# First attention of a four-stage transformer kernel: heads packed in row tiles of 32 rows, and zero matmuls in the waits

## What was changed

The heads lie in four row tiles of 32 rows, and each head has its own rows: 6 rows of its own split terms, a row for its maximum, 6 rows of the head before with minus signs, and a row for that head's maximum. A product takes only the 32 rows of one head, so GpSimd's key copies go (`own_keys`, `early_keys`); in their place DMAs fill the rows once, by way of a buffer in HBM. The score step works on two neighbouring heads in two different row tiles. A score bank gets its mask once, for head 0, and is then moved from head to head through all 32; the exponent banks get it in one key half of each four heads. The maxima of four heads go to their rows in three DMAs instead of one. All heads share one output bank with 24 rows in each column tile (before: two chunks of sixteen heads with 12 rows), and there are 24 exponential buffers instead of 16, with separate ones for the last four heads. `keep_busy` issues matmuls of zeros (bf16, 128 x 512) whose output nobody reads: 40 ahead of the last top-k's mask, some at the first steps of the heads, two at each of two divide steps, and 22 or 24 ahead of the transposes that begin each of the later stages.

```diff
...
+        k.filler, k.filler_made = sb(ctx, "filler", [P, 512], BF16), signal("filler_made")
...
+def keep_busy(k, bank, times):
+
+    k.pe.wait_ge(k.filler_made, 1)
+    for _ in range(times):
+        k.nc.tensor.matmul(k.ps[:, bank, :], k.ident_bf[:, :], k.filler[:, :], start=True, stop=True)
+
+
...
-CHUNK = 16
-CHUNKS_A = HA // CHUNK
-TURN_FIRST = (0, 4, 8, 12, 16, 20, 24, 28)
-LAST_TURN = TURN_FIRST[-1]
+ROW_TILES = 4
+TURN = 4
+STEPS = HA // ROW_TILES
+LAST_TURN = HA - TURN
 LAG_A = 3
-EARLY_KEYS = 6
-
-
-def turn_of(n):
-
-    turn = sum(first <= n for first in TURN_FIRST) - 1
-    first = TURN_FIRST[turn]
-    return turn, first, (*TURN_FIRST, HA)[turn + 1] - first
+STACKED = 16 * (4 + 12 * ROW_TILES)
+
+
+def place_of(n):
+
+    return 32 * (n % ROW_TILES), n // ROW_TILES
 
...
 def order_of_attention_a():
 
 
-    order = [("own_keys", n) for n in range(EARLY_KEYS, 10)] + [("values",)] + [("own_keys", n) for n in range(10, HA)]
-    maxima = [("scores", n, pair) for n in range(HA) for pair in range(2)]
-    order += [maxima.pop(0)] + [("top", NT - 1, i) for i in range(8)]
+    maxima = [("scores", i, pair) for i in range(HA + 1) for pair in range(2)]
+    order = [("values",), maxima.pop(0), ("busy", 5, 40)] + [("top", NT - 1, i) for i in range(8)]
     for t in range(NT):
-        order += [maxima.pop(0), ("turn", t)]
-    exps = [(n, keys) for turn, first in enumerate(TURN_FIRST[:-1]) for keys in range(2)
-            for n in range(first, TURN_FIRST[turn + 1])]
+        order += [maxima.pop(0), ("turn", t), ("busy", 5, 2)]
+    exps = [(n, keys) for turn in range(LAST_TURN // TURN) for keys in keys_in_turn(turn)
+            for n in range(TURN * turn, TURN * turn + TURN)]
 
     def next_maxima():
         if maxima:
             order.append(maxima.pop(0))
-            for first, end in zip(TURN_FIRST, TURN_FIRST[1:]):
-                if order[-1] == ("scores", end, 1):
-                    order.append(("place", first, end))
+            i, pair = order[-1][1:]
+            if pair == 1 and i > TURN and i % TURN == 1:
+                order.append(("place", i - 1 - TURN))
+            elif (i, pair) == (HA, 1):
+                order.append(("place", LAST_TURN))
 
     weighted = []
-    for i, (n, keys) in enumerate(exps):
-        while n in TURN_FIRST and ("place", n, n + turn_of(n)[2]) not in order[:-LAG_A]:
+    for n, keys in exps:
+        while n % TURN == 0 and ("place", n) not in order[:-LAG_A]:
             next_maxima()
+            if n == 0:
+                order.append(("busy", 5, 2))
         order.append(("exp", n, keys, 0))
-        if i % 2 == 0:
-            if weighted:
-                order.append(weighted.pop(0))
-            else:
-                next_maxima()
-        else:
-            next_maxima()
-            next_maxima()
+        next_maxima()
         order.append(("exp", n, keys, 1))
-        if n % 4 == 3:
-            weighted += [("weighted", n // 4, keys, j) for j in range(2)]
-    assert not maxima
-    order.append(("place", LAST_TURN, HA))
-    for n in range(LAST_TURN, HA):
-        for keys in range(2):
+        if weighted and n % 2:
+            order.append(weighted.pop(0))
+        if n % TURN == TURN - 1:
+            weighted += [("weighted", n // TURN, keys, j) for j in range(2)]
+    while maxima:
+        next_maxima()
+    for keys in range(2):
+        for n in range(LAST_TURN, HA):
             order.append(("last_exp", n, keys))
             if weighted:
                 order.append(weighted.pop(0))
-        if n % 4 == 3:
-            weighted += [("weighted", n // 4, keys, j) for keys in range(2) for j in range(2)]
+        weighted += [("weighted", LAST_TURN // TURN, keys, j) for j in range(2)]
     return order + weighted + finish_steps()
+
+
+def keys_in_turn(turn):
+
+    return (1, 0) if turn % 2 else (0, 1)
 
...
 def finish_steps():
     for t in range(NT + 2):
         if t < NT:
             steps.append(("divide", t))
+            if 1 <= t < NT - 1:
+                steps.append(("busy", 6, 2))
         if 1 <= t <= NT:
...
-    nc.gpsimd.memset(a.qs[96:STACK, :, :].bitcast(F32), 0.0).then_inc(k.pool_setup, 1)
-    pool.wait_ge(k.pool_setup, 6)
-    nc.gpsimd.memset(a.ks[96:STACK, :, :], 1.0).then_inc(k.pool_setup, 1)
+    nc.gpsimd.memset(a.qs[:, :, :].bitcast(F32), 0.0).then_inc(k.pool_setup, 1)
+    nc.gpsimd.memset(a.ks[:, :, :].bitcast(F32), -1.0).then_inc(k.pool_setup, 1)
+
+    Q_HIGH, Q_LOW, K_HIGH, K_LOW, MINUS = 0, 1, 2, 3, 2
+    terms = nc.dram_tensor("qk_terms", (6, KA, S), F32).ap()
+    k_minus, ones = p.z[KA:2 * KA, 0:2, :], p.z[0:ROW_TILES * STEPS, 2, :]
+
+    pool.wait_ge(k.pool_setup, STACKS_EDGED)
+    nc.gpsimd.memset(k.filler[:, :], 0.0).then_inc(k.filler_made, 1)
+    pool.wait_ge(k.filler_made, 1)
...
-        elif kind == "early_keys":
-            n, = at
-            pool.wait_ge(p.stacked, 16 * 12)
-            pool.wait_ge(a.own_step_made, 1)
-            pool.wait_ge(p.sim_made, NT - 1)
-            pool.wait_ge(a.own_keys_made, n)
-            nc.gpsimd.tensor_scalar(a.early_keys[:, n, :], a.ks[:, n // CHUNK, :], a.own_step[:, n:n + 1], None,
-                                    ALU.mult).then_inc(a.own_keys_made, 1)
...
...
             sp.wait_ge(p.qk_split, 1)
-            for u in range(2):
-                for t, (q_src, k_src) in enumerate(((p.qk_hi, p.qk_hi), (p.qk_lo, p.qk_hi), (p.qk_hi, p.qk_lo))):
-                    for dst, src, first in ((a.qs, q_src, 0), (a.ks, k_src, KA)):
-                        at_u = first + 32 * u
-                        nc.sync.dma_start(dst[32 * t:32 * t + 32, u, :].bitcast(F32),
-                                          src[at_u:at_u + 32, :].bitcast(F32)).then_inc(p.stacked, 16)
+            for i, part in enumerate((p.qk_hi, p.qk_lo)):
+                nc.sync.dma_start(terms[i], part[0:KA, :].bitcast(F32)).then_inc(p.terms_sent, 16)
+                nc.sync.dma_start(terms[2 + i], part[KA:2 * KA, :].bitcast(F32)).then_inc(p.terms_sent, 16)
+            sp.wait_ge(p.minus_made, 3)
+            for i in range(2):
+                nc.sync.dma_start(terms[4 + i], k_minus[:, i, :]).then_inc(p.terms_sent, 16)
+            sp.wait_ge(k.pool_setup, STACKS_EDGED)
+            for r in range(ROW_TILES):
+                nc.sync.dma_start(a.ks[32 * r + OWN_MAX:32 * r + OWN_MAX + 1, :, :].bitcast(F32),
+                                  ones[STEPS * r:STEPS * r + STEPS, :]).then_inc(p.stacked, 16)
+            sp.wait_ge(p.terms_sent, 16 * 6)
+            of_tile = terms.rearrange("i (s r e) c -> i r e s c", r=ROW_TILES, e=2)
+            for r in range(ROW_TILES):
+                for t, (q, key) in enumerate(((Q_HIGH, K_HIGH), (Q_LOW, K_HIGH), (Q_HIGH, K_LOW))):
+                    own, before = 32 * r + 2 * t, 32 * r + BEFORE + 2 * t
+                    late, tile = (0, r - 1) if r else (1, ROW_TILES - 1)
+                    for stack, term, term_before in ((a.qs, q, q), (a.ks, key, key + MINUS)):
+                        nc.sync.dma_start(stack[own:own + 2, :, :].bitcast(F32),
+                                          of_tile[term, r]).then_inc(p.stacked, 16)
+                        nc.sync.dma_start(stack[before:before + 2, late:STEPS, :].bitcast(F32),
+                                          of_tile[term_before, tile, :, 0:STEPS - late]).then_inc(p.stacked, 16)
...
-    N_EX, N_KEYS = 16, 28
+    N_EX = 24
     EXP_BANKS, OUT_BANK, SIDE_BANK = (4, 5), 6, 7
-    GROUPS = CHUNK // 4
-    first_keys = sb(mem, "first_keys", [STACK, CHUNK - EARLY_KEYS, S], F32R)
...
+    def seeds(n, keys):
+
+        return n % TURN == 0 and (n == 0 or keys_in_turn(n // TURN)[0] != keys)
 
...
         elif kind == "scores":
-            n, pair = at
-            pe.wait_ge(own_keys_made, n + 1)
-            if n:
-                pe.wait_ge(maxes_made, nth_scores(n - 1, pair) + 1)
-            if n in TURN_FIRST:
-                pe.wait_ge(a.mask_made, 2 * pair + 2)
-                for t in range(2 * pair, 2 * pair + 2):
+
+            i, pair = at
+            pe.wait_ge(p.stacked, STACKED)
+            if i:
+                pe.wait_ge(maxes_made, nth_scores(i - 1, pair) + 1)
+            for n, t in ((i, 2 * pair), (i - 1, 2 * pair + 1)):
+                if n == 0:
+                    pe.wait_ge(a.mask_made, t + 1)
                     nc.tensor.matmul(ps[:, t, :], k.ident_bf[:, :], a.mask[:, t, :], start=True, stop=True)
-            for t in range(2 * pair, 2 * pair + 2):
-                s = nc.tensor.matmul(ps[:, t, :], a.qs[0:96, n // CHUNK, t * P:t * P + P], own_keys(n)[0:96, :],
-                                     start=False, stop=True, skip_group_check=True)
+            for n, t in ((i, 2 * pair), (i - 1, 2 * pair + 1)):
+                if 0 <= n < HA:
+                    first, at_step = place_of(n)
+                    rows = slice(first, first + (32 if n else TERMS))
```

(183 more changed lines are left out.)

65 lines of the change are left out of this document (28 added, 37 removed).

## The computation

```python
# x: (4, 512, 512); D = 512, K = 64, NUM_HEADS = 32, HEAD_DIM = 2, S = 512
xn = layernorm(x) * gamma + beta
h = einsum('bsd,fd->bsf', xn, W1)
pair = relu(h[:, :, None, :] - h[:, None, :, :] + b1)
pair = relu(einsum('bijf,gf->bijg', pair, W2) + b2)
sim = einsum('bijg,og->bijo', pair, W3)[..., 0] + b3[0]      # diagonal set to 0
_, top_idx = top_k(sim, int(S * 0.1))
mask = 0 at top_idx, -inf elsewhere                           # one mask for all heads
q, k, v = split(einsum('bsd,ed->bse', xn, Wqkv) + bqkv)       # each (b, s, 64)
scores = einsum('bhid,bhjd->bhij', heads(q), heads(k)) / sqrt(2) + mask
attn = softmax(scores)
ao = einsum('bhij,bhjd->bhid', attn, heads(v))
out = x + einsum('bsk,dk->bsd', ao, Wout) + bout
```

## Baseline

| | before |
|---|---|
| median of 3 runs, us | 765.07 |
| the profiled execution, us | 764.88 |
| span of its slowest core, us | 763.6 |
| spans of the 8 cores, us | 759.2 to 763.6 |
| PE busy, us (share of the span) | 689.0 (90%) |
| PE weight loads (PEld) | 394.7 (52%) |
| DVE | 475.6 (62%) |
| ACT | 426.3 (56%) |
| POOL | 151.8 (20%) |

### One profiled run, no edit

One profiled execution on the slowest core, in us unless ns is written; L12 is line 12 of the kernel. 1 busy time (PEld: TensorE's weight loads), 2 busy tenths in 40 slices (PEclk: granted clock), 3 DMA queues, 4 the chain that ended last, 5 costly groups with the idle time before them and its releaser, 6 DMA issues. The chain is left out here.

```text
span 763.6 us, 10952 instructions; the slowest of 8 cores (759.2 to 763.6 us)
## 1 busy us (share of the span) xinstructions
PE 689.0 (90%) x4270; PEld 394.7 (52%) x4270; DVE 475.6 (62%) x899; ACT 426.3 (56%) x686; POOL 151.8 (20%) x103
## 2 busy tenths in 40 slices
PE   2699999999999993899997869999997988968998
PEld 2243343343433332454452348888885544538997
DVE  4768779979988968866661276344345334556333
ACT  1478898888888870466665535333331213645552
POOL 1000000000005009940000024523220300016552
PEclk9799999999999995999999869999999998999999
DMA  4014000000000000000000065332331392018500
GB/s 101 0 39 129 1 1 2 1 1 1 3 1 1 1 1 1 1 1 1 3 1 0 0 214 186 93 114 84 98 109 42 89 267 57 2 54 310 174 2 27
DMA packets 12485, 42.29 MB, mean 55 GB/s; under 512 B 3233, under 2 KB 4273, under 8 KB 11922
## 3 DMA queue, kind: packets, MB, share of 16 engines
q1 hardware_dynamic: 11858, 41.03, 17.3%
q10 hardware_dynamic: 576, 0.56, 0.3%
HBM read 37.05 MB, written 3.67 MB: 53 GB/s over the span
## 5 line engine op out<-in xcount | busy, mean ns | idle before, releaser
L760 DVE TENSOR_SCALAR pair_in<-key_words,row_words 128x512 f32<-128x512 f32 x448 | 184.9, 488 | 20.2 <-PE ps L638 19.3
L848 ACT ACTIVATE pair_mid<-ps,row_bias 128x512 f32<-128x512 f32 x224 | 147.9, 688 | 34.3 <-PE ps L638 29.5
L638 PE MATMUL ps<-pair_in,w_hi 128*64 128x512 f16 x896 | 147.0, 393 | 2.9 <-DVE pair_in L760 2.8
L1458 POOL TENSOR_TENSOR ffn_up_lo<-ffn_raw,ffn_up_hi 128x1024 fp32r<-128x1024 f32 x32 | 77.7, 2428 | 189.7 <-ACT ffn_up_hi L1430 189.7
L1119 DVE TENSOR_REDUCE maxes<-ps 128x2 f32<-128x1024 f32 x64 | 75.3, 1219 | 38.9 <-PE ps L1037 38.7
L638 PEld LDWEIGHTS ps<-pair_in,w_hi 128*64 128x64 f16 x896 | 51.7, 109 | 77.0 <-issue 16.4
L638 PE MATMUL ps<-pair_in,w_lo 128*64 128x512 f16 x448 | 89.1, 391 | 0.0
L1162 ACT ACTIVATE ex<-ps 128x512 f32<-128x512 f32 x112 | 61.5, 595 | 31.2 <-PE ps L1056 30.0
L1409 DVE TENSOR_TENSOR ffn_down_lo<-ffn_raw,ffn_down_hi 128x512 fp32r<-128x512 f32 x32 | 47.3, 1482 | 25.4 <-ACT ffn_down_hi L1436 25.3
L653 PE MATMUL ps<-pair_mid,w_slide 128*32 128x512 f32 x512 | 61.6, 598 | 0.0
L1398 DVE TENSOR_TENSOR ffn_inner<-ffn_silu,ps 128x512 f32<-128x512 f32 (+1 forms) x32 | 17.7, 554 | 62.9 <-PE ps L1357 60.4
(11 more groups left out here) (233 smaller groups left out, 994.2 us busy)
## 6 DMA issues: line engine op xcount, KB each, us to landing
ffn_raw<-in_w_ffn SPq DMA_DIRECT2D x32, 768.0 KB, 5.0
qk_sent<-qk_halves SPq DMA_DIRECT2D x4, 768.0 KB, 7.3
wb_qk<-in_wb_qk SPq DMA_DIRECT2D x1, 2048.0 KB, 13.9
stack<-qk_sent SPq DMA_DIRECT2D x8, 256.0 KB, 8.7
stack<-qk_sent SPq DMA_DIRECT2D x4, 384.0 KB, 7.8
lam_in<-in_lambdas SPq DMA_DIRECT2D x1, 1024.0 KB, 6.1
wb_v<-in_wb_v SPq DMA_DIRECT2D x1, 1024.0 KB, 15.9
wb_proj<-in_wb_proj SPq DMA_DIRECT2D x1, 1024.0 KB, 17.9
```

Source lines behind the costliest of these rows:

```text
L638: s = nc.tensor.matmul(ps[F2 * half:F2 * half + F2, bank + which, :], w_part[:, :], words.rearrange("p (s two) -> p s two", two=2)[:, :, o ...
L760: s = nc.vector.tensor_scalar(p.pair_in[:, (4 * n + i) % N_PAIR, :], p.key_words[:, :], p.row_words[:, row:row + 1], None, ALU.min)
L848: nc.scalar.activation(p.pair_mid[:, n % NG, which, :], ps[:, bank + which, :], ACT.Relu, bias=bias).then_inc(p.mid_made, 1)
L1458: nc.gpsimd.tensor_tensor(up_lo[:, room, :], raw_of(f, u)[:, 0:WU], up_hi[:, room, :].bitcast(F32), ALU.subtract).then_inc(f.up_lo_made, 1)
```

## On the chip

Slower: a run takes 8.6% more time than it did.

The changed kernel is slower: the ratio of its time to that of the kernel before is 1.0857, with a 95% interval of 1.0836 to 1.0877. The profiled execution took 829.48 us (before: 764.88). The median of its four executions, 854.03 us, includes two in which one die ran at a lower clock; the ratio leaves such executions out.

A forecast was written before the change was run, and what follows sets the result against it. The prediction took TensorE at the full clock to bound the heads. It summed 17 us from 56 shorter passes, 5 behind them, 2 and 5 at seams and the heads' start to 29 us: 765 to 736 us, range 720 to 752.

The forecast's parts named there:

- bound by TensorE at the full clock: Heads, 318 to 404 us: TensorE busy for 85.89 of 86.00 us at the full clock, so taking its work saves time.
- The overlap: Scores in the heads: two in different row tiles can run at once, part of taking work from TensorE.
- the later maxima: Start of the heads: first exponentials need 12 reductions instead of 8, about 3 us lost, included in the sum.
- the pass of 1.42 us: Heads: estimated new time for one key half of a head; 0.30 us less over 56 passes saves 17 us.
- a pass of 1.72 us by reductions: Heads before, 318 to 404 us: 86.00 us over 50 VectorE reductions, one reduction and two exponentials a pass.
- Behind the loop: 404 to 432 us: earlier last maxima, and two weighted products instead of four after the last exponential, win 5 us.
- The zero matmuls at the seams: 432 to 448 us and the 6.1 us wait: may win 2 us; two later seams and heads' start together 5.
- The way to the other side: Row tiles don't overlap or switching stalls TensorE, pass stays 1.7 us, zeros overrun waits: near 765, at worst 772; slower 0.04.

## Review

### Why the prediction was wrong

The prediction was 736 us, 720 to 752, with a chance of 0.86 for faster; the changed kernel took 829.48 us, 8.6% more than before.

**The main cause is TensorE's clock.** The prediction said that the heads are bound by TensorE at the full clock, and took work from it at that clock. That the clock would stay was never asked, and this is the step that failed. With products over 32 rows the granted clock of the heads went from 1.00 to 0.50, the lower of its two levels (1.2 GHz). The heads, from the last tile's mask to the copy of their sums, took 205.5 us instead of 133.3. With the same order and the same number of products over all 128 rows (which mixes four heads in a product, so that only the time counts) the clock was 0.98, the heads took 152.3 us, and the kernel 775.88: 53.2 of the 72.2 us lost are the rows'. With the products of the kernel before cut to 32 rows and its order left alone, the clock stayed at 0.50 and the kernel took 861.83 us. Neither the overlap of products nor the zero matmuls are needed for it: the cut kernel before has neither, and the changed kernel without zero matmuls stays at 0.50 as well.

**Over 32 rows the clock did not come back.** On the slowest core of each kernel the clock falls at a wait at the start of the heads: to 0.50 before (290 to 300 us), to 0.83 on average over 128 rows (310 to 320 us), to 0.50 after. Over 96 to 112 and over 128 rows it was back at 1.00 by 320 us; in the changed kernel it stayed at 0.50 until 476 us. How many rows carry values does not explain it: in the kernel before at most 14 rows of a product add anything (the other key rows are zeros), and in the changed kernel 14 of the 32.

**What the clock follows is not the busy share of the page.** TensorE was busy for 87% of the stretch at 0.50 with 32 rows, for 83% of the stretch at 0.98 with 128 rows, and for all of 64 us at 0.50 in the kernel before cut to 32 rows. The Trainium skill, page "TensorE: Matmul & The Clock Gate", Part 1 on the clock gate, says that the gate is set by how busy the engine has recently been. These three stretches do not order that way by their recorded busy time; the measurements decide. What in the 32 rows the gate answers to stays open. Four cores of the cut kernel before came back to 1.00 for 25 to 45 us, so it is not the row count alone.

**The overlap was right.** The prediction let two scores in different row tiles run at once. They do: at the full clock two take 0.50 us, where two in one row tile take 0.72 (in the cut kernel before) and two over 128 rows 0.73. The Trainium skill, page "TensorE: Matmul & The Clock Gate", section "Why this matters for your kernels", says that small products in distinct row groups run concurrently, while one with 32 rows takes as long as one with 128; the trace agrees, with these numbers. With the overlap, reductions came 1.15 us apart, but only for the first microseconds of the heads, until the clock fell.

**The new order costs time even at full clock.** The prediction priced the later maxima (12 reductions instead of 8 ahead of the first exponentials) at 3 us, once. They cost at each four heads. The new order makes one score step a pass (one key half of a head) and no more, so the maxima of the next four heads come just when they are due: TensorE waits up to 1.3 us for the reduction issued right ahead, and then for the DMA of the maxima. Over 128 rows at the full clock four heads take 17.0 us, against 14.3 before; with the maxima sent further ahead, 15.6. So the pass of 1.42 us (11.4 us for four heads) had no ground in the order of the steps. It was set against a pass of 1.72 us by reductions, which run ahead of the exponentials; by exponentials the pass before was 1.77.

Of the 19.0 us that the heads lose over 128 rows, the run with the maxima further ahead won back 3.4; no run shows the cause of the rest. Nor did any run hold 32 rows at 1.00 through the whole of the heads without added work. An estimate from the 62 score steps of two heads, 0.73 - 0.50 = 0.23 us each, gives the overlap 14 us at most there, 152.3 - 14 = 138 us for the heads. Against that stands that the cut kernel before took 16.0 us for four heads on the core whose clock came back, 1.7 more than over 96 to 112 rows. So it is not shown that the change would have won even at the full clock.

**Behind the loop** the prediction took 5 us, for earlier last maxima and fewer weighted products. From the last single exponential to the copy of the sums it is 413.7 to 431.6 us before, 17.9; 477.0 to 500.7 after, 23.7, much of it at the lower clock; 431.8 to 448.0 over 128 rows, 16.2. At full clock 1.7 us are won there, not 5.

**The zero matmuls at the seams** were right in kind and too large: the kernel before with them alone took 0.6% less (0.3 to 1.0%), 4.7 us instead of 7, and its time behind the heads went from 332.0 to 327.7 us. The zeros ahead of the last mask won nothing.

**The way to the other side that the prediction named** was that row tiles do not overlap or that switching between tiles holds TensorE up, so that the pass stays at 1.7 us and the time at 765 to 772. The pass became 2.84 us: a clock that stays down through the heads was not among its cases.

### What to carry to other kernels

Before products are cut to fewer rows, ask what the granted clock will do: the rows that TensorE had to spare can be what brings it back to the higher level, and a stage that it bounds then loses far more than the overlap wins (heads of 205.5 us against 152.3 with the same steps over 128 rows). Zero matmuls hold the clock cheaply in a wait that is there anyway (4.7 us won at the seams), but inside the loop of the heads they cost what they give: 0.27 us each, 52.5 us here. And a step that sends a result off should stand some steps behind the one that makes it, with its user some steps behind that; otherwise each round pays for the way, here 1.4 of 17.0 us for each four heads.

### What was not expected of the hardware

- Matmuls over 32 rows, recorded busy for 64.00 of 64.00 us, ran at a granted clock of 0.50; over 96 to 112 rows, in the same order, at 1.00.
- Matmuls of zeros keep the clock up too: with 40 of them over 128 rows from 283 to 293 us it was still 1.00 when the last mask began at 295.2 us, where the kernel before was at 0.50 from 290 to 300 us. From 300 to 305 us it was 0.50 on the slowest core.
- A zero matmul over 128 rows with 64 columns of weights cost 0.27 us in the loop at clock 1.00, where 0.22 was the estimate.
